# Row tiles of stage 1 stored in pairs, and the split kept for one pair of five

**Trace summary.** The page is one execution under the profiler, slowest core; times in us unless marked ns, Lnnn a source line. Parts: engine busy times, 40 slices in busy tenths (PEclk is TensorE's granted clock), DMA queues, the critical chain, the costliest instruction groups (busy, mean ns, idle before and its releaser), DMA issues.

```text
span 832.3 us, 11714 instructions; the slowest of 8 cores (819.3 to 832.3 us)
## 1 busy us (share of the span) xinstructions
PE 696.7 (84%) x4555; PEld 657.1 (79%) x4555; DVE 652.0 (78%) x823; ACT 383.0 (46%) x520; POOL 418.2 (50%) x151
## 2 busy tenths in 40 slices
PE   1767888878697789999999899989999998997730
PEld 0656777767577689999999899989999997997620
DVE  6899999999999684756556667676767565999998
ACT  2233434343443555565555357545755524853430
POOL 2846765564775553645444444444444410355654
PEclk9989998898999999999999999999999998999975
DMA  8534323241424344546461824283426108276633
GB/s 239 162 117 127 109 81 112 78 127 64 126 87 167 127 146 171 186 148 198 166 204 50 283 108 160 115 271 130 156 109 221 65 1 273 106 254 236 220 145 126
DMA packets 72502, 124.25 MB, mean 149 GB/s; under 512 B 2736, under 2 KB 63296, under 8 KB 69376
## 3 DMA queue, kind: packets, MB, share of 16 engines
q1 hardware_dynamic: 72448, 123.51, 43.8%
HBM read 97.26 MB, written 26.23 MB: 148 GB/s over the span
## 4 chain that ended last, share of the span: by engine, by line
PE 57%; DVE 33%; DMA 5%; issue 3%; POOL 1%; ACT 0%; DVEq 0%; SPq 0%; POOLq 0%
PE psum L1371 38%; DVE pairs L900 9%; PE psum L1280 9%; DVE tile_max L630 9%; DVE row_lo L614 4%; PE psum L1285 4%; DMA load_ring<-in_x_keys 3%; DVE result L906 2%; PE psum L1424 2%; PE psum L1311 1%; DVE load_ring L703 1%; PE psum L1257 1%; DMA early_rows<-in_x_rows 1%; PE psum L1265 1%; DMA sig_all<-sig_scratch 1%
## 5 line engine op out<-in xcount | busy, mean ns | idle before, releaser
L973 POOL TENSOR_TENSOR key_lo<-load_ring,key_hi 128x1024 fp32r<-128x1024 f32 (+1 forms) x57 | 109.3, 1936 | 185.1 <-ACT key_hi L1084 185.1
L1371 PE MATMUL psum<-vq_hi,key_hi 128*128 128x258 f32 x380 | 108.4, 285 | 1.1 <-ACT key_maxT L1048 1.1
L1371 PE MATMUL psum<-vq_hi,key_lo 128*128 128x258 f32 x380 | 107.9, 284 | 0.0
L1371 PE MATMUL psum<-vq_lo,key_hi 128*128 128x258 f32 x380 | 107.8, 284 | 0.0
L1371 PE MATMUL psum<-o_hi,g_hi 128*128 128x320 f32 x320 | 103.4, 323 | 0.0
L762 DVE RECIPROCAL attn_inv<-psum 128x2 f32<-128x2 f32 x100 | 17.1, 171 | 109.4 <-PE psum L1371 109.3
L1371 PE MATMUL psum<-o_lo,g_hi 128*128 128x320 f32 x320 | 100.0, 313 | 0.0
L1371 PE MATMUL psum<-o_hi,g_lo 128*128 128x320 f32 x320 | 99.7, 312 | 0.0
L979 POOL TENSOR_TENSOR o_lo<-out,o_hi 128x1280 fp32r<-128x1280 f32 x20 | 76.7, 3834 | 27.8 <-ACT o_hi L1092 27.8
L766 DVE SCALAR_TENSOR_TENSOR out<-psum,attn_inv,out 128x256 f32<-128x256 f32 x200 | 87.6, 480 | 3.7 <-DVE attn_inv L762 0.2
L1371 PE MATMUL psum<-fused_split,p_hi 128*128 128x320 f32 x320 | 73.9, 320 | 11.8 <-ACT comp L1217 11.8
(11 more groups left out here) (185 smaller groups left out, 2010.3 us busy)
## 6 DMA issues: line engine op xcount, KB each, us to landing
out<-in_x_pos SPq DMA_DIRECT2D x20, 1280.0 KB, 6.9
load_ring<-in_x_keys SPq DMA_DIRECT2D x20, 1280.0 KB, 6.9
load_ring<-in_x_rows SPq DMA_DIRECT2D x10, 1280.0 KB, 7.4
y_scratch<-y_out SPq DMA_DIRECT2D x20, 640.0 KB, 3.0
out<-result SPq DMA_DIRECT2D x19, 640.0 KB, 3.4
load_ring<-y_scratch SPq DMA_DIRECT2D x6, 1280.0 KB, 7.4
late_rows<-in_x_rows SPq DMA_DIRECT2D x5, 1280.0 KB, 7.2
early_rows<-in_x_rows SPq DMA_DIRECT2D x4, 1280.0 KB, 7.2
```

Of the source, the lines that this page charges most:

```text
L973: pool.tensor_tensor(piece_of(by_place(key_lo_of(s)), n), piece_of(slot4(s % 2), n), piece_of(by_place(key_hi_of(s)), n).bitcast(F32), ALU ...
L1371: last = pe.matmul(dst, a, x, start=(n == 0), stop=(n == 3 * len(pairs_) - 1))
```

**Old kernel.**

| what | before |
|---|---|
| time, median of 3 (lowest to highest) | 835.46 us (835.4 to 836.13) |
| span of the profiled execution, slowest core | 832.3 us |
| spans of the eight cores | 819.3 to 832.3 us |
| stretch from 190 to 280 us, end of stage 1: VectorE, TensorE, GpSimd, ScalarE busy | 86.92, 72.99, 56.11, 37.08 us of 90 |
| the same stretch: granted TensorE clock, DMA share | 0.91, 0.35 |
| stretch from 280 to 700 us, stage 2: TensorE busy, granted clock | 400.23 us of 420, 0.99 |

**Task.**

```python
v = x.reshape(B, C, N)                       # C = 256, N = 25600
key_sm = softmax(v, axis=1)
q_sm = softmax(v, axis=2)                    # over the 25600 positions
vq = einsum('bcn,bdn->bcd', v, q_sm)         # stage 1
out = einsum('bcn,bcd->bnd', key_sm, vq)     # stage 2 and later
out = gamma * out + x
y = einsum('bchw,oc->bohw', out, conv_w) + conv_b
...                                          # Haar transform, two 1x1 convolutions, gates, inverse transform
```

**Modification.** Two tiles of a chunk are now one pair: in memory, the two rows of a channel stand side by side, so that a slot is `[128, 5 pairs, 258 channels, 2]` where it was `[128, 10 tiles, 258 channels]`. The host lays out `x_rows` in this order. `expo` and `m_row` have the same layout. `tile_max` now reads, for each channel, five pairs of neighbours, and `key_max` and both operands of the plain matmuls read with a step of two elements. The split is kept for the last pair of a chunk (two tiles instead of four) from chunk 2 on, and its parts are stored tile by tile. The low part of the rows is made by GpSimd, between the subtraction and `expo_lo`, and no longer by VectorE. The first load and its maximum cover four tiles instead of five. Some declarations are also moved in memory.

```diff
+PAIRS = TILES // 2
-SPLIT_TILES = 4
-SPLIT_TILES_OF = {0: 0, 1: 0, **{s: SPLIT_TILES // 2 for s in range(2, 5)}}
+FIRST_PAIRS = 2
+FIRST_SPLIT = 2
-HELP = {0: 4, 1: 4}
+HELP = {0: 2, 1: 2}
...
-            expo = [sb(f"expo{k}", [P, TILES, C], F32, area) for k in range(EXPOS - 1)] + [last_expo]
+            expo = [sb(f"expo{k}", [P, PAIRS, C, 2], F32, area) for k in range(EXPOS - 1)] + [last_expo]
...
-        rows = [early_rows, *load_ring, late_rows]
+        def in_pairs(tile):
+            return tile[:].rearrange("p a c -> p (a c)").rearrange("p (k c i) -> p k c i", k=PAIRS, i=2)
+
+        rows = [in_pairs(tile) for tile in (early_rows, *load_ring, late_rows)]
+
+        def x_rows_of(s, first=0, end=PAIRS):
+            return rows[s % SLOTS][:, first:end, 0:C, :]
+
+        def by_channel(pairs_):
+            return pairs_.rearrange("p k c i -> p c k i")
+
+        def m_row_over(s, n):
+            return m_row[s % 2][:].rearrange("p (a c) i -> p a c i", a=1).broadcast_to([P, n, C, 2])
+
+        def last_pair(pairs_):
+            return pairs_[:, PAIRS - 1].rearrange("p c i -> p i c")
...
         @block.vector
-            def low_rows(s):
-                n = split_tiles(s)
-                if n:
-                    dve.wait_ge(row_hi_ready, splits(s))
-                    dve.tensor_tensor(row_lo[s % 2][:, 0:n, 0:C], x_rows_of(s, TILES - n),
-                                      row_hi[s % 2][:, 0:n, 0:C].bitcast(F32), ALU.subtract).then_inc(row_lo_ready, 1)
...
-                dve.tensor_reduce(tile_max[:], x_rows_of(s).rearrange("p r c -> p c r"), AX.X, ALU.max).then_inc(
-                    tile_max_ready, 1)
+                dve.tensor_reduce(tile_max[:], by_channel(x_rows_of(s)), AX.XY, ALU.max).then_inc(tile_max_ready, 1)
...
-                dve.tensor_reduce(key_max[:, s, :], x_rows_of(s), AX.X, ALU.max).then_inc(keymax_ready, 1)
+                dve.tensor_reduce(key_max[:, s, :].rearrange("p (k i) -> p k i", i=2),
+                                  x_rows_of(s).rearrange("p k c i -> p k i c"), AX.X, ALU.max).then_inc(keymax_ready, 1)
...
-                low_rows(s + 1)
                 if s + 3 < S:
                     tile_maxima(s + 3)
                 merge(s)
...
         @block.gpsimd
+            def low_rows(s):
+                if s >= FIRST_SPLIT:
+                    pool.wait_ge(row_hi_ready, splits(s))
+                    pool.tensor_tensor(row_lo[s % 2][:, :, 0:C], last_pair(x_rows_of(s)),
+                                       row_hi[s % 2][:, :, 0:C].bitcast(F32), ALU.subtract).then_inc(row_lo_ready, 1)
...
+                pool.tensor_tensor(expo[s % EXPOS][:, first:PAIRS], x_rows_of(s, first), m_row_over(s, PAIRS - first),
+                                   ALU.subtract).then_inc(shifted, 1)
+                low_rows(s)
                 if s:
                     low_expo(s - 1)
...
         @block.scalar
-                act.activation(m_row[s % 2][:], m_bank[:, 0:C], ACT.Copy).then_inc(m_row_ready, 1)
+                act.activation(m_row[s % 2][:], m_bank[:, 0:C].rearrange("p (c i) -> p c i", i=1).broadcast_to([P, C, 2]),
+                               ACT.Copy).then_inc(m_row_ready, 1)
...
+                    act.activation(row_hi[s % 2][:, :, 0:C], last_pair(x_rows_of(s)), ACT.Copy).then_inc(row_hi_ready, 1)
...
         @block.tensor
+                    k, i = r // 2, r % 2
+                    split = s >= FIRST_SPLIT and k == PAIRS - 1
...
-                            last = pe.matmul(chunk_bank[s % 2][t][:, 0:width], expo[s % EXPOS][:, r, cols],
-                                             rows[s % SLOTS][:, r, 0:width], start=(r == 0), stop=(r == TILES - 1))
+                            last = pe.matmul(chunk_bank[s % 2][t][:, 0:width], expo[s % EXPOS][:, k, cols, i],
+                                             rows[s % SLOTS][:, k, 0:width, i], start=(r == 0), stop=(r == TILES - 1))
...
-    x_rows = blocks.transpose(0, 5, 4, 3, 6, 1, 2).reshape(B, S, P, TILES, C)
+    x_rows = blocks.transpose(0, 5, 4, 3, 6, 1, 2).reshape(B, S, P, PAIRS, 2, C).transpose(0, 1, 2, 3, 5, 4).reshape(
+        B, S, P, PAIRS, 2 * C)
```

More of the change, by code:

```diff
@@ L120, in build @@
         with ExitStack() as area:
-            last_expo = sb("last_expo", [P, TILES, C], F32, area)
+            last_expo = sb("last_expo", [P, PAIRS, C, 2], F32, area)
+            first_max = sb("first_max", [P, 2, C], F32, area)
+            m_row = [sb(f"m_row{k}", [P, C, 2], F32, area) for k in range(2)]
             expo_hi, expo_lo, row_hi, row_lo = [], [], [], []
@@ L125, in build @@
                                            (row_lo, "row_lo", C + 2)):
-                    tiles.append(sb(f"{name}{k}", [P, SPLIT_TILES, width], F32R, area))
-            first_max = sb("first_max", [P, 2, C], F32, area)
+                    tiles.append(sb(f"{name}{k}", [P, 2, width], F32R, area))
         with ExitStack() as area:
@@ L162, in build @@
         with ExitStack() as area:
-            expo = [sb(f"expo{k}", [P, TILES, C], F32, area) for k in range(EXPOS - 1)] + [last_expo]
+            expo = [sb(f"expo{k}", [P, PAIRS, C, 2], F32, area) for k in range(EXPOS - 1)] + [last_expo]
             late_rows = sb("late_rows", [P, TILES, C + 2], F32, area)
             tile_max = sb("tile_max", [P, C], F32, area)
-            m_row = [sb(f"m_row{k}", [P, C], F32, area) for k in range(2)]
             vqT = sb("vqT", [P, CT, C + 1], F32, area)
@@ L361, in parity @@
             return half.rearrange("p (h a w) -> p h a w", a=2, w=W2)[:, :, q // 2, :]
-        rows = [early_rows, *load_ring, late_rows]
[L365 to L370, removed]
+        def in_pairs(tile):
[9 more added lines that the diff above has]
+            return pairs_[:, PAIRS - 1].rearrange("p c i -> p i c")
         def splits(s):
-            return len([n for n in range(s + 1) if split_tiles(n)])
+            return max(0, s + 1 - FIRST_SPLIT)
         def expo_parts(s):
@@ L442, in _, with flat @@
             tiled = "(t p) o -> p t o"
+            def flat(pairs_):
+                return pairs_.rearrange("p k c i -> p k (c i)")
             def load_rows(s):
-                sp.dma_start(x_rows_of(s), x_rows[s]).then_inc(rows_loaded[s % SLOTS], 16)
+                sp.dma_start(flat(x_rows_of(s)), x_rows[s]).then_inc(rows_loaded[s % SLOTS], 16)
             for dst, src in ((vec[:], vectors), (ident[:], identity)):
                 sp.dma_start(dst, src).then_inc(small_loaded, 16)
-            sp.dma_start(x_rows_of(0, 0, TILES // 2), x_rows[0][:, 0:TILES // 2]).then_inc(first_rows_loaded, 16)
-            sp.dma_start(x_rows_of(0, TILES // 2), x_rows[0][:, TILES // 2:TILES]).then_inc(rows_loaded[0], 16)
+            sp.dma_start(flat(x_rows_of(0, 0, FIRST_PAIRS)), x_rows[0][:, 0:FIRST_PAIRS]).then_inc(first_rows_loaded, 16)
+            sp.dma_start(flat(x_rows_of(0, FIRST_PAIRS)), x_rows[0][:, FIRST_PAIRS:PAIRS]).then_inc(rows_loaded[0], 16)
             load_rows(1)
@@ L572, in _ @@
                 dve.memset(small[:, 12 + 2 * t:14 + 2 * t], 1.0 - t).then_inc(reset, 1)
-            dve.memset(load_ring[0][:, :, C:C + 2], 1.0).then_inc(reset, 1)
-            dve.memset(load_ring[1][:, :, C:C + 2], 1.0).then_inc(reset, 1)
+            dve.memset(rows[1][:, :, C:C + 2, :], 1.0).then_inc(reset, 1)
+            dve.memset(rows[2][:, :, C:C + 2, :], 1.0).then_inc(reset, 1)
             dve.memset(mapsT[:], 0.0).then_inc(reset, 1)
@@ L585, in _ @@
                     dve.tensor_copy(tile[:, :, C:C + 2], small[:, n:n + 2].rearrange("p (a c) -> p a c", a=1).broadcast_to(
-                        [P, SPLIT_TILES, 2]))
+                        [P, 2, 2]))
             dve.wait_ge(small_loaded, 32)
@@ L621, in first_tile_maxima @@
                     dve.wait_ge(semaphore, 16)
-                    dve.tensor_reduce(first_max[:, n, :], x_rows_of(0, n * TILES // 2, (n + 1) * TILES // 2).rearrange(
-                        "p r c -> p c r"), AX.X, ALU.max).then_inc(first_max_ready, 1)
+                    part = x_rows_of(0, FIRST_PAIRS) if n else x_rows_of(0, 0, FIRST_PAIRS)
+                    dve.tensor_reduce(first_max[:, n, :], by_channel(part), AX.XY, ALU.max).then_inc(first_max_ready, 1)
                 dve.wait_ge(first_max_ready, 2)
@@ L648, in help_shift @@
                 n = HELP[s]
-                dve.tensor_tensor(expo[s % EXPOS][:, 0:n], x_rows_of(s, 0, n), m_row[s % 2][:].rearrange(
-                    "p (a c) -> p a c", a=1).broadcast_to([P, n, C]), ALU.subtract).then_inc(helped, 1)
+                dve.tensor_tensor(expo[s % EXPOS][:, 0:n], x_rows_of(s, 0, n), m_row_over(s, n), ALU.subtract).then_inc(
+                    helped, 1)
             def key_maxima(s):
-                dve.tensor_reduce(key_max[:, s, :], x_rows_of(s), AX.X, ALU.max).then_inc(keymax_ready, 1)
+                dve.tensor_reduce(key_max[:, s, :].rearrange("p (k i) -> p k i", i=2),
```

(54 more changed lines are left out.)

**Forecast.** VectorE bounds stage 1 at about 12.5 us a chunk, then TensorE at 8.85 us: 3.65 us over 20 chunks is 73 us, less 16 us leaves 57 us, so 778 us, range 767 to 800 us.

**After the run.** The edit saved 6.6% of the run time.

The changed kernel takes 784.82 and 777.74 us, mean 781.3 us, against 835.43 us before, which is 54 us less. The ratio on record is 0.9342, with a 95% interval of 0.9274 to 0.9409.

A forecast was written before the change was run, and what follows sets the result against it.

The forecast's parts named there:

- That VectorE bounds stage 1, and that TensorE would after the change: Stage 1: VectorE busy nearly all the time, about 12.5 us a chunk; after the change 7.1 us, with TensorE the bound.
- The maximum would fall from 4.93 to 2.8 us: `tile_max` on VectorE, stage 1: with pairs only every second element jumps, so 2.8 us; `key_max` stays at 2.8 us.
- TensorE would need 8.85 us a chunk: Stage 1: 32 plain pieces 6.95 us, 12 split pieces 1.45 us and transposes 0.45 us make TensorE's chunk 8.85 us.
- The way to the slower side: TensorE's plain pieces pay 1.75 for the step of two: chunk 14.1 us, kernel about 867 us; chance of slower 0.07.
- GpSimd would need 7.5 us a chunk: Stage 1: GpSimd's subtraction 5.3 us plus two low parts of 512 elements, about 1.1 us each, make 7.5 us.
- 73 us from the chunks less 16 us for everything else: 3.65 us over 20 chunks, less 16 us for first chunks, weight products, faster row loads and the last chunk: 57 us.
- `row_lo` as 3.31 us of work, `tile_max` as 2.1 us of gain beside it: VectorE's chunk in stage 1: 12.5 us less 2.1 us from `tile_max` and 3.3 us from `row_lo` leaves 7.1 us.

**Why the prediction was right.**

The kernel went from 835.4 to 781.3 us, 54 us less. The main cause is that VectorE no longer has, in each chunk, a subtraction with both operands in SBUF, the on-chip memory of the rows, that waits for GpSimd. With that one instruction put back on VectorE, and nothing else changed, the kernel took 812.7 us. With a reduction of the same size at the same place, which does not wait, the median core took 765.3 us on the die whose clock was not lowered, against 828.0 us for the kernel before and 768.3 to 773.1 us for the changed one. And the kernel of before without any pair, but with that subtraction on GpSimd and two split tiles, was 54 us faster on that measure, where the change brings some 57. What limits the gain is TensorE's floor: its chunk takes 9.19 us, and what relieves VectorE beyond that brings little.

- **That VectorE bounds stage 1, and that TensorE would after the change.** Right. VectorE went from 86.41 to 73.37 us busy of the 90 us between 100 and 190 us, TensorE from 71.58 to 87.47 us, and the granted clock there from 0.88 to 1.00.
- **The maximum would fall from 4.93 to 2.8 us, because only every second element is a jump, and the other maximum would stay at 2.81 us with a step of two.** Right in both numbers: 2.81 and 2.81 us. With the same pairs read by jumps it took 4.85 us. The reason as given was short of the number: with half of the jumps gone and each priced alike, the maximum would have landed half way, at 3.9 us. What is measured is that a jump after every second element costs nothing, and that the other maximum, whose every step is two elements, pays nothing either. The Trainium skill, in "SBUF — State Buffer", Specifications (TRN2), says that SBUF is read in lines of 16 bytes and that two hits on a line are needed for full bandwidth. This case agrees: two float32 neighbours are enough, and so is a step of two.
- **TensorE would need 8.85 us a chunk.** It needs 9.19 us. The plain pieces read both operands with a step of two and take 0.228 instead of 0.217 us; without the pairs they took 0.217 us again. 32 of them make 0.35 us, which is the whole miss, 7 us over 20 chunks. The forecast left this term out of its sum. The way to the slower side that it named, that TensorE would pay a factor of 1.75, did not come: it paid 5%.
- **GpSimd would need 7.5 us a chunk.** It needs 5.7 + 1.3 + 1.3 = 8.3 us. Still under TensorE, but with little room: four split tiles instead of two brought it to 10.7 us a chunk and the kernel to 804.2 us.
- **73 us from the chunks less 16 us for everything else.** From the steady chunk, (12.5 - 9.19) x 20 = 66 us; stage 1's last product ended 51.2 us earlier on the slowest core, so 15 us went to the start, the weight products and the end, and the slowest span fell by 49.3 us. Six of the eight cores did better: on them the last split product began 55.5 to 58.4 us earlier, so only 8 to 11 us went there. The times fell by 54 us where 57 were forecast (781.3 us against 778 us). That this is closer than the 7 us by which the chunk was missed is in part luck: on most cores the 16 us were too much by about as much.
- **The step that was read wrongly: `row_lo` as 3.31 us of work, `tile_max` as 2.1 us of gain beside it.** The sum was not touched by it, since only TensorE's floor entered, but the account of the parts was. The subtraction is 0.68 us of work for 512 elements, and mostly 4.4 to 5.9 us when it is started inside GpSimd's subtraction. Halving its size gave nothing: with two split tiles, the subtraction on VectorE and the maximum by jumps, the kernel took 836.4 us, as before the change. And the faster maximum, the aim of the pair layout, was worth 24 us with the subtraction on VectorE and 3 us without it (3 to 9 us on the median core of a die).

The trace of the kernel before already shows that 3.31 us was no price of work. Its subtraction of 1024 elements took 1.21 us where it was started ahead of GpSimd's, and 4.49 us where it was started inside it (start us, us, engine, line, operation):

```profile
232.78 1.21 DVE L614 TENSOR_TENSOR row_lo<-early_rows,row_hi 128x1024 fp32r<-128x1024 f32 x1
...
244.31 4.49 DVE L614 TENSOR_TENSOR row_lo<-load_ring,row_hi 128x1024 fp32r<-128x1024 f32 x1
```

```profile
233.62 5.47 POOL L961 TENSOR_TENSOR last_expo<-load_ring,m_row 128x2560 f32<-128x2560 f32 x1 [7.65 <-ACT m_row L1017]
...
242.51 5.20 POOL L961 TENSOR_TENSOR expo<-load_ring,m_row 128x2560 f32<-128x2560 f32 x1 [1.07 <-ACT m_row L1017]
```

The Trainium skill, in "SBUF — State Buffer", SBUF: two separate sides, says that VectorE and GpSimd share one pair of ports under an exclusive lock, which a VectorE instruction with two SBUF inputs has to get for the whole instruction when GpSimd's instruction reads SBUF. The traces agree: with the subtraction back on VectorE, one that was started 0.4 us into GpSimd's instruction ended 0.55 us after that instruction's end, while a reduction beside such an instruction took 0.68 us, and so did a subtraction with one operand in PSUM, where TensorE's products lie.

**What to carry to other kernels.**

Read the spread of an instruction before pricing it by its mean: 682 ns at the least and a median of 5482 ns for one form (512 elements, with the subtraction on VectorE and the maximum by jumps) say that it waits, and then what helps is to move it to the engine it waits for, or to another form, and not to make it smaller. Two reliefs of one engine do not add up when a second engine's floor lies close: work out that floor first (here 9.19 us), and see whether one of the two is already enough. A layout that makes one reader fast can be paid by others: here 0.35 us a chunk on TensorE and 0.5 us on GpSimd, and nothing in the maximum over the channels.

**What the runs showed of the hardware.**

- A tiny VectorE instruction can wait through several GpSimd instructions in a row: `chan_max`, the running maximum on two numbers per partition, took 3.39 us until three of them had ended. From 20 to 220 us its median was 0.16 us before, 0.39 us in the changed kernel and 0.91 us with four split tiles, where GpSimd is 53.9, 70.5 and 79.6 us busy of 90. It was 0.16 us in the kernel without pairs too, with GpSimd 67.5 us busy, so GpSimd's load alone does not decide it. On the slowest core, VectorE's share of the first subtraction took 4.59 us instead of 1.23 us in the second chunk.
- Two operands are not the only case that waits. In the changed kernel two conversions of 50 elements, with one operand in SBUF (`key_parts`), took 2.53 us together when started at 151.28 us, inside GpSimd's subtraction; before, with GpSimd idle beside them, 0.27 us.
- TensorE reading float32 operands with a step of two elements takes 5% longer for a plain piece of 257 columns (0.228 against 0.217 us).
- GpSimd's subtraction of 2560 elements takes 5.20 us by single tiles and 5.71 us in pairs with the repeated row of maxima; its subtraction of 512 elements takes 1.3 us with a step of one or of two in one operand.
